# New orders of the loads and of all five engines' steps in a fused cross-attention and FFN kernel

### What does this kernel compute?

```python
def layernorm(x):
    m = mean(x); v = var(x)
    return (x - m) / sqrt(v + 1e-5)

# x, ctx: (16, 128, 1024) float32; 32 query heads, 8 key/value heads, head size 32
Q = layernorm(x) @ Wq + bq        # 1024 x 1024
K = ctx @ Wk + bk                 # 1024 x 256
V = ctx @ Wv + bv                 # 1024 x 256
w = softmax(Q K^T / sqrt(32))     # 4 query heads share one key/value head
x = x + (w V) @ Wo + bo           # 1024 x 1024
h = layernorm(x); h[..., 819:] *= -4
x = x + scale * (h @ kernel)      # kernel: 1024 x 1024 of zeros and ones
```

### What was edited?

The steps are the same, and only who makes which low part differs, with one exchange below. The first kvx piece is loaded ahead of x; the transposes of x on TensorE come second instead of third; the x2 loads come ahead of the last two Wo pieces. GpSimd makes the low parts of kvx piece 6 instead of 4, 5 and 9, and 15 halves of Wq and Wo pieces instead of 18; VectorE makes the others. `pt_out` of unit 15 moves from ScalarE to VectorE, that of unit 13 the other way. ScalarE, VectorE and TensorE start the first softmax unit before the last q_outs of the first half, and the order of the later units, of `pt_out` and of `project` differs. The first 9 and last few lines of TensorE's table and part of its middle are shown; the other four are whole.

```diff
@@ -71,89 +71,88 @@
 SP_STEPS = (
-    ("load_x", 0), ("load_raw", 0), ("load_raw", 1), ("load_raw", 2), ("load_raw", 3), ("load_raw", 4),
-    ("load_raw", 5), ("load_x", 1), ("load_raw", 6), ("load_raw", 7), ("load_raw", 9), ("load_cols",),
-    ("load_raw", 8), ("load_raw", 10), ("load_raw", 11), ("load_raw", 12), ("load_raw", 13), ("load_raw", 14),
-    ("load_raw", 15), ("load_raw", 16), ("load_raw", 17), ("load_raw", 18), ("load_bo",), ("load_raw", 19),
-    ("load_raw", 20), ("load_raw", 21), ("load_raw", 22), ("load_raw", 23), ("load_raw", 24), ("load_x2", 0),
-    ("load_x2", 1), ("store", 0, 0), ("store", 0, 1), ("store", 1, 0), ("store", 1, 1), ("store", 1, 2),)
+    ("load_raw", 0), ("load_x", 0), ("load_raw", 1), ("load_raw", 2), ("load_raw", 3), ("load_raw", 4),
+    ("load_raw", 5), ("load_raw", 6), ("load_x", 1), ("load_raw", 7), ("load_raw", 9), ("load_raw", 8),
+    ("load_raw", 10), ("load_raw", 11), ("load_raw", 12), ("load_cols",), ("load_raw", 13), ("load_raw", 14),
+    ("load_raw", 15), ("load_raw", 16), ("load_raw", 17), ("load_raw", 18), ("load_raw", 19), ("load_bo",),
+    ("load_raw", 20), ("load_raw", 21), ("load_raw", 22), ("load_x2", 0), ("load_x2", 1), ("load_raw", 23),
+    ("load_raw", 24), ("store", 0, 0), ("store", 0, 1), ("store", 1, 0), ("store", 1, 1), ("store", 1, 2),)
 
 POOL_STEPS = (
-    ("inv_std", 0), ("split_lo", 4, 0, 1), ("split_lo", 5, 0, 1), ("inv_std", 1), ("split_lo", 9, 0, 1),
-    ("split_lo", 8, 0, 2), ("scale_consts",), ("split_lo", 12, 1, 2), ("split_lo", 13, 0, 2),
-    ("split_lo", 14, 0, 1), ("split_lo", 15, 1, 2), ("split_lo", 16, 0, 1), ("normalise", 0),
-    ("split_lo", 18, 0, 2), ("normalise", 1), ("split_lo", 18, 1, 2), ("normalise", 2), ("normalise", 3),
-    ("normalise", 4), ("normalise", 5), ("split_lo", 17, 1, 2), ("normalise", 6), ("split_lo", 19, 1, 2),
-    ("load_ffn",), ("normalise", 7), ("normalise", 8), ("split_lo", 20, 0, 2), ("normalise", 9),
-    ("normalise", 10), ("split_lo", 20, 1, 2), ("split_lo", 21, 0, 2), ("normalise", 11), ("normalise", 12),
-    ("normalise", 13), ("split_lo", 23, 1, 2), ("normalise", 14), ("normalise", 15), ("split_lo", 24, 0, 2),
-    ("add_bo", 0), ("split_lo", 24, 1, 2), ("add_bo", 1), ("inv_std", 2), ("inv_std", 3),)
+    ("inv_std", 0), ("split_lo", 6, 0, 1), ("inv_std", 1), ("split_lo", 8, 1, 2), ("split_lo", 11, 1, 2),
+    ("scale_consts",), ("split_lo", 13, 0, 2), ("split_lo", 14, 1, 2), ("split_lo", 13, 1, 2),
+    ("split_lo", 14, 0, 2), ("split_lo", 16, 0, 2), ("split_lo", 15, 1, 2), ("split_lo", 16, 1, 2),
+    ("split_lo", 18, 0, 2), ("normalise", 0), ("normalise", 1), ("split_lo", 19, 1, 2), ("normalise", 2),
+    ("normalise", 3), ("normalise", 4), ("split_lo", 19, 0, 2), ("split_lo", 17, 0, 2), ("normalise", 5),
+    ("normalise", 6), ("normalise", 7), ("split_lo", 18, 1, 2), ("load_ffn",), ("normalise", 8),
+    ("normalise", 9), ("normalise", 10), ("normalise", 11), ("normalise", 12), ("add_bo", 0), ("normalise", 13),
+    ("normalise", 14), ("normalise", 15), ("split_lo", 24, 1, 2), ("add_bo", 1), ("inv_std", 2), ("inv_std", 3),)
 
 ACT_STEPS = (
-    ("split_hi", 0), ("split_hi", 1), ("split_hi", 2), ("split_hi", 3), ("split_hi", 4), ("split_hi", 5),
-    ("split_hi", 6), ("split_hi", 7), ("xt_out", 0), ("split_hi", 9), ("split_hi", 8), ("xt_out", 1),
-    ("split_hi", 10), ("k_out", 0), ("split_hi", 12), ("split_hi", 11), ("k_out", 1), ("split_hi", 13),
-    ("split_hi", 14), ("split_hi", 15), ("q_out", 0, 0), ("q_out", 0, 1), ("split_hi", 16), ("q_out", 0, 2),
-    ("split_hi", 17), ("q_out", 0, 3), ("split_hi", 18), ("exps", 0), ("exps", 1), ("q_out", 1, 0), ("exps", 2),
-    ("q_out", 1, 1), ("split_hi", 20), ("exps", 3), ("exps", 4), ("exps", 5), ("exps", 6), ("split_hi", 19),
-    ("q_out", 1, 2), ("exps", 7), ("y_out", 0), ("exps", 8), ("q_out", 1, 3), ("split_hi", 21), ("pt_out", 5),
-    ("exps", 9), ("exps", 10), ("exps", 11), ("exps", 12), ("y_out", 1), ("split_hi", 24), ("exps", 13),
-    ("exps", 14), ("split_hi", 22), ("split_hi", 23), ("y_out", 2), ("exps", 15), ("pt_out", 14),
-    ("pt_out", 15), ("y_out", 3), ("x2t_out", 0), ("x2t_out", 1),)
+    ("split_hi", 0), ("split_hi", 1), ("split_hi", 2), ("split_hi", 3), ("split_hi", 4), ("xt_out", 0),
+    ("split_hi", 5), ("split_hi", 6), ("split_hi", 7), ("split_hi", 9), ("split_hi", 8), ("xt_out", 1),
+    ("split_hi", 10), ("split_hi", 11), ("split_hi", 12), ("k_out", 0), ("split_hi", 13), ("q_out", 0, 0),
+    ("split_hi", 14), ("q_out", 0, 1), ("k_out", 1), ("split_hi", 16), ("split_hi", 15), ("exps", 0),
+    ("q_out", 0, 2), ("split_hi", 18), ("q_out", 0, 3), ("exps", 1), ("q_out", 1, 0), ("exps", 2),
+    ("split_hi", 19), ("q_out", 1, 1), ("exps", 3), ("exps", 4), ("split_hi", 17), ("exps", 5), ("exps", 6),
+    ("q_out", 1, 2), ("exps", 7), ("y_out", 0), ("split_hi", 20), ("q_out", 1, 3), ("split_hi", 21),
+    ("exps", 8), ("pt_out", 5), ("exps", 9), ("exps", 10), ("exps", 11), ("exps", 12), ("y_out", 1),
+    ("exps", 13), ("split_hi", 23), ("exps", 14), ("exps", 15), ("split_hi", 22), ("y_out", 2),
+    ("split_hi", 24), ("pt_out", 13), ("pt_out", 14), ("y_out", 3), ("x2t_out", 0), ("x2t_out", 1),)
 
 DVE_STEPS = (
-    ("x_stats", 0), ("split_lo", 0, 0, 1), ("split_lo", 1, 0, 1), ("split_lo", 2, 0, 1), ("x_norm", 0),
-    ("split_lo", 3, 0, 1), ("x_stats", 1), ("split_lo", 6, 0, 1), ("split_lo", 7, 0, 1), ("x_norm", 1),
-    ("xt_out", 0), ("xt_out", 1), ("split_lo", 8, 1, 2), ("split_lo", 10, 1, 2), ("split_lo", 10, 0, 2),
-    ("k_copy", 0), ("split_lo", 11, 0, 2), ("split_lo", 12, 0, 2), ("split_lo", 11, 1, 2),
-    ("split_lo", 13, 1, 2), ("k_out", 0), ("q_out", 0, 0), ("k_out", 1), ("q_out", 0, 1),
-    ("split_lo", 15, 0, 2), ("v_out", 0), ("q_out", 0, 2), ("row_max", 0), ("v_out", 1), ("q_out", 0, 3),
-    ("row_max", 1), ("row_max", 2), ("recip", 0), ("q_out", 1, 0), ("k_copy", 1), ("recip", 1), ("row_max", 3),
-    ("q_out", 1, 1), ("pt_out", 0), ("recip", 2), ("row_max", 4), ("row_max", 5), ("recip", 3), ("row_max", 6),
-    ("pt_out", 1), ("recip", 4), ("pt_out", 2), ("recip", 5), ("split_lo", 17, 0, 2), ("pt_out", 3),
-    ("recip", 6), ("row_max", 7), ("pt_out", 4), ("row_max", 8), ("recip", 7), ("q_out", 1, 2), ("y_out", 0),
-    ("split_lo", 19, 0, 2), ("q_out", 1, 3), ("recip", 8), ("row_max", 9), ("row_max", 10), ("pt_out", 6),
-    ("row_max", 11), ("recip", 9), ("pt_out", 7), ("recip", 10), ("row_max", 12), ("row_max", 13),
-    ("recip", 11), ("pt_out", 8), ("recip", 12), ("row_max", 14), ("pt_out", 9), ("y_out", 1), ("pt_out", 10),
-    ("recip", 13), ("split_lo", 21, 1, 2), ("pt_out", 11), ("row_max", 15), ("recip", 14),
-    ("split_lo", 22, 1, 2), ("split_lo", 22, 0, 2), ("pt_out", 12), ("y_out", 2), ("recip", 15),
-    ("split_lo", 23, 0, 2), ("pt_out", 13), ("x2_out", 0, 0), ("y_out", 3), ("x2_out", 0, 1), ("x2_stats", 0),
-    ("x2_norm", 0), ("x2t_out", 0), ("x2_out", 1, 0), ("x2_out", 1, 1), ("x2_stats", 1), ("ffn_out", 0, 0),
-    ("x2_norm", 1), ("x2t_out", 1), ("ffn_out", 0, 1), ("ffn_out", 1, 0), ("ffn_out", 1, 1), ("ffn_out", 1, 2),)
+    ("split_lo", 0, 0, 1), ("x_stats", 0), ("split_lo", 1, 0, 1), ("x_norm", 0), ("split_lo", 2, 0, 1),
+    ("split_lo", 3, 0, 1), ("split_lo", 4, 0, 1), ("xt_out", 0), ("split_lo", 5, 0, 1), ("x_stats", 1),
+    ("split_lo", 7, 0, 1), ("x_norm", 1), ("split_lo", 9, 0, 1), ("split_lo", 8, 0, 2), ("xt_out", 1),
+    ("split_lo", 10, 0, 1), ("split_lo", 11, 0, 2), ("split_lo", 12, 1, 2), ("split_lo", 12, 0, 2),
+    ("k_copy", 0), ("k_out", 0), ("q_out", 0, 0), ("q_out", 0, 1), ("row_max", 0), ("k_out", 1), ("v_out", 0),
+    ("split_lo", 15, 0, 2), ("v_out", 1), ("row_max", 1), ("q_out", 0, 2), ("recip", 0), ("q_out", 0, 3),
+    ("row_max", 2), ("recip", 1), ("q_out", 1, 0), ("row_max", 3), ("row_max", 4), ("pt_out", 0), ("recip", 2),
+    ("row_max", 5), ("q_out", 1, 1), ("k_copy", 1), ("recip", 3), ("recip", 4), ("row_max", 6), ("pt_out", 1),
+    ("pt_out", 2), ("row_max", 7), ("pt_out", 3), ("recip", 5), ("recip", 6), ("row_max", 8), ("q_out", 1, 2),
+    ("split_lo", 17, 1, 2), ("recip", 7), ("y_out", 0), ("row_max", 9), ("pt_out", 4), ("q_out", 1, 3),
+    ("row_max", 10), ("recip", 8), ("split_lo", 20, 1, 2), ("pt_out", 6), ("row_max", 11), ("recip", 9),
+    ("pt_out", 7), ("split_lo", 20, 0, 2), ("recip", 10), ("row_max", 12), ("pt_out", 8), ("recip", 11),
+    ("row_max", 13), ("pt_out", 9), ("recip", 12), ("pt_out", 10), ("row_max", 14), ("y_out", 1),
+    ("pt_out", 11), ("row_max", 15), ("recip", 13), ("pt_out", 12), ("split_lo", 21, 1, 2),
+    ("split_lo", 23, 0, 2), ("recip", 14), ("split_lo", 21, 0, 2), ("y_out", 2), ("split_lo", 22, 1, 2),
+    ("split_lo", 22, 0, 2), ("recip", 15), ("split_lo", 24, 0, 2), ("split_lo", 23, 1, 2), ("pt_out", 15),
+    ("x2_out", 0, 0), ("y_out", 3), ("x2_out", 0, 1), ("x2_stats", 0), ("x2_norm", 0), ("x2t_out", 0),
```

(56 more changed lines are left out.)

### What did one profiled run look like?

The page is one execution under the profiler, slowest core; times in us unless marked ns, Lnnn a source line. Parts: engine busy times, 40 slices in busy tenths (PEclk is TensorE's granted clock), DMA queues, the critical chain, the costliest instruction groups (busy, mean ns, idle before and its releaser), DMA issues.

```text
span 115.5 us, 1930 instructions; the slowest of 8 cores (113.4 to 115.5 us)
## 1 busy us (share of the span) xinstructions
PE 104.7 (91%) x680; PEld 85.6 (74%) x680; DVE 75.0 (65%) x134; ACT 63.0 (55%) x185; POOL 63.0 (55%) x62
## 2 busy tenths in 40 slices
PE   4936899999999789789899899999999999999991
PEld 4925899998999679688868786858885786555460
DVE  0073657959569999599878985999304737766031
ACT  4024739359997935996999599997211003003000
POOL 7722299740439920657897889949999020030000
PEclk9997559999999999999999999999999999999999
DMA  2899999995838099800008999900000000020222
GB/s 54 200 301 287 325 320 298 321 346 166 307 79 321 9 285 255 341 27 0 6 0 308 196 252 373 329 4 0 3 0 0 6 0 0 0 91 0 91 91 91
DMA packets 6233, 17.56 MB, mean 152 GB/s; under 512 B 592, under 2 KB 1104, under 8 KB 6224
## 3 DMA queue, kind: packets, MB, share of 16 engines
q1 hardware_dynamic: 5184, 15.34, 43.1%
q0 software_dynamic: 1040, 2.10, 6.1%
HBM read 15.34 MB, written 1.05 MB: 142 GB/s over the span
## 4 chain that ended last, share of the span: by engine, by line
PE 51%; DVE 18%; ACT 14%; DMA 7%; issue 7%; SPq 1%; DVEq 0%
PE bank L851 19%; PE bank L883 11%; DMA kvx_raw<-kvx 7%; DVE qy L632 7%; ACT pr L516 6%; PE bank L744 5%; PE bank L755 4%; PE bank L821 4%; DVE kpk L605 3%; ACT kpk L499 3%; ACT wq_s L485 3%; PE bank L833 3%; PE bank L806 2%; DVE nb L640 2%; PE bank L769 2%
## 5 line engine op out<-in xcount | busy, mean ns | idle before, releaser
L784 PE MATMUL bank<-xt,wq_s 128*128 128x256 f32 x192 | 26.1, 287 | 1.5 <-DVE qy L632 1.3
L784 PEld LDWEIGHTS bank<-xt,wq_s 128*128 128x128 f32 x192 | 24.0, 191 | 3.1 <-DVE qy L632 1.8
L516 ACT ACTIVATE pr<-bank,nb 128x128 f32<-128x128 f32 x64 | 22.9, 413 | 5.6 <-DVE nb L640 5.6
L440 POOL TENSOR_TENSOR pr<-pr,rsum 128x512 f32<-128x512 f32 x16 | 18.1, 1139 | 9.2 <-DVE rsum L647 9.2
L851 PE MATMUL bank<-wo_a,qy 128*128 128x512 f32 x60 | 16.3, 403 | 0.3 <-issue 0.3
L516 ACT ACTIVATION_READ_ACCUMULATOR pr<-bank,nb 128x1 f32 x64 | 16.2, 253 | 0.0
L428 POOL TENSOR_TENSOR wq_s<-raw,wq_s 128x512 fp32r<-128x512 f32 (+1 forms) x6 | 10.4, 1749 | 8.3 <-ACT wq_s L485 8.3
L883 PE MATMUL bank<-ffn_s,xnt 128*128 128x512 f16 (+2 forms) x80 | 14.4, 337 | 0.0
L851 PEld LDWEIGHTS bank<-wo_a,qy 128*128 128x128 f32 x60 | 10.6, 188 | 2.6 <-issue 0.5
L485 ACT ACTIVATE kvx_s<-kvx_raw 128x768 fp32r<-128x768 f32 (+2 forms) x9 | 7.0, 774 | 10.1 <-DMA kvx_raw<-kvx 9.9
L883 PEld LDWEIGHTS bank<-ffn_s,xnt 128*128 128x128 f16 x80 | 7.1, 98 | 6.8 <-issue 0.5
(11 more groups left out here) (59 smaller groups left out, 173.2 us busy)
## 6 DMA issues: line engine op xcount, KB each, us to landing
raw<-wq SPq DMA_DIRECT2D x8, 512.0 KB, 14.8
raw<-wo SPq DMA_DIRECT2D x8, 512.0 KB, 6.9
kvx_raw<-kvx SPq DMA_DIRECT2D x7, 384.0 KB, 10.2
ffn_s<-ffn_w POOLq DMA_DIRECT2D x1, 2048.0 KB, 13.1
x_raw<-x SPq DMA_DIRECT2D x2, 512.0 KB, 8.1
x<-x SPq DMA_DIRECT2D x2, 512.0 KB, 7.2
out<-x SPq DMA_DIRECT2D x3, 256.0 KB, 2.0
bo_s<-bo SPq DMA_DIRECT2D x1, 512.0 KB, 5.0
```

What stands on the lines that cost most here:

```text
L440: pool.tensor_tensor(pr[n % PR][:, :, :], pr[n % PR][:, :, :], rsum[n % 2][:, :].unsqueeze(2).broadcast_to([P, U4, P]), ALU.mult).then_inc ...
L516: last = act.activation(pr[n % PR][:, u, :], score[n % AHEAD][:, u * P:(u + 1) * P], ACT.Exp, bias=nb[n % AHEAD][:, u:u + 1], accum_out=su ...
L784: last = pe.matmul(q_bank[j][g][:, 0:TOK], wq_s[j][:, k // 2, w_part, k % 2, g * P:(g + 1) * P], xt[:, k, x_part, :], start=k == 0 and (w_ ...
```

### How long did it take before?

| what | before |
|---|---|
| time, median of 3 | 116.8 us |
| the profiled execution | 117.27 us, span 115.5 us on its slowest core (113.4 to 115.5 over the cores) |
| TensorE matmul busy | 104.7 us, 91% |
| VectorE busy | 75.0 us, 65% |
| ScalarE busy | 63.0 us, 55% |
| GpSimd busy | 63.0 us, 55% |
| read from HBM | 15.34 MB |
| mean granted TensorE clock, by core | 0.97 to 1.0 |

### Did it help?

Change in run time: -5.2%.

The kernel after took 110.91 us (110.07 to 111.46, 4 runs) against 116.98 us; the ratio is 0.9477, 95% interval 0.9405 to 0.9549, so it is 5.2% faster. The forecast was 115.3 us.

What follows compares the result with a forecast made beforehand. The prediction took TensorE to bound the kernel almost everywhere, busy 104.7 of 115.5 us. Its sum was 116.8 - 1.0 (start) - 0.8 (softmax) + 0.3 (VectorE) = 115.3 us, 8 times in 10 between 113.4 and 117.9.

Steps and rivals of the forecast that it cites:

- The change can only win back TensorE's gaps: Whole kernel: no matmul added or removed, so only TensorE's gaps can be won, 3.1 us at the start and 3.3 us later.
- 3.3 us of idle time of TensorE from 36 to 75 us: Softmax stage: TensorE's gaps of 2.12 + 0.44 + 0.76 us, of which the change should fill part.
- the first row maximum and exps that stand earlier: Softmax stage: standing before the last two q_outs of the first half, they start the chain sooner and save 0.8 us.
- VectorE's 12.09 busy us of 14: From 36 to 50 us: VectorE's busy time before the change, read beside the 3.8 us of low parts it takes over.
- VectorE's added work: Middle of the kernel: VectorE takes low parts from GpSimd, 3.8 us of work, counted as 0.3 us lost.
- The relief of GpSimd: Middle of the kernel: giving up two kvx low parts and three halves frees 7.2 us on GpSimd.
- the earlier first kvx piece and the transposes put second: Start: the piece lands some 1.7 us sooner and transposes fill TensorE's wait for chunk 1; 1.0 us saved by the third chunk.
- The rival of a slower kernel: Start and early scores: transposes hold up TensorE's queue, scores wait on VectorE; costs 1.5 us, 118.3 us; chance of slower 0.28.

### Why the prediction missed the size of the gain

**The main cause.** The kernel is 5.2% faster because the new order of the softmax stage keeps ScalarE and TensorE supplied at the same time, and most of that comes only from the order as a whole. The order was cut in three: the start (to the last kv chunk), the lead-in (the q steps and the first four softmax units) and the late part (everything behind). With the old start and the new lead-in and late part together the kernel took 111.73 us, 0.957 of before. The lead-in alone gave 0.994, the late part alone 0.986; by themselves they would add up to 2.0%, and they give 4.3%. The profiles say the same: from the first q step to the last matmul the cores take 86.5 us before (median), 85.3 with the lead-in alone, 84.9 with the late part alone, and 81.3 with both. In the stretch from 36 to 75 us ScalarE is busy 32.6 of 39 us before, 35.7 with the lead-in alone, 33.0 with the late part alone, and 37.7 with both.

**How the parts need each other.** In the old order the first exp starts at 44.0 us; the new lead-in starts it near 38 us. But with the old late order the last exp then starts at 76.6 us instead of 79.5, as ScalarE waits again for row maxima (2.5 us in all). With the new late order alone, the late first exp holds back everything behind it. With both, the exps run from 38.1 to 72.4 us in the kernel after, and ScalarE's wait for row maxima falls from 5.6 to 0.3 us. That the two need each other is shown by the runs; which single step of the late order does it was not tried. Whether ScalarE or TensorE is the last limit of the new stage is open too, since both are full from 50 to 62 us. One stall that the late order removes was seen, in one profile. With the new start and lead-in but the old late order, ScalarE waited on five of eight cores 1.6 to 2.6 us for the load of a Wo piece whose high part stood ahead of the fourth unit's exps, TensorE stood 2.5 to 3.5 us, and in that wait or right behind it its clock fell to half. These five cores took 85.8 to 88.1 us from the first q step to the last matmul, the other three 85.0 to 85.2.

**"The change can only win back TensorE's gaps" was right; what was counted of them was not.** The prediction saw 3.3 us of idle time of TensorE from 36 to 75 us and took 0.8 us of it, for the first row maximum and exps that stand earlier. That is the step that failed, and in three ways. Of the 3.3 us, 3.1 were won back, not 0.8. It gave the new order of the later units no term at all, and without that order the new lead-in was worth 0.7 us. That this is near the 0.8 us that the prediction gave the earlier first exps is luck, for no row stood behind the 0.8. And 3.3 us was not all that TensorE had lost: busy time counts a matmul until its modelled end (groups of six are listed with 0.88 us and give way to the next after 0.72), so short delays between groups vanish in it. Measured from start to start, TensorE lost 6.9 us from the first q step to the transposes of x2 in the kernel before, and 2.1 us after. The stage gave 5.5 us on the slowest core (from the first q step to the last matmul 81.1 us instead of 86.6), seven times the 0.8: 3.1 us from visible idle time, 2.4 us from what no idle time showed.

**What the prediction did not ask is what ScalarE waits for.** It read VectorE's 12.09 busy us of 14, and took 0.3 us off the gain for VectorE's added work. VectorE is busier after (79.7 us instead of 75.0), and nothing shows a cost. The waits name the trouble: in the kernel before the exps wait 5.6 us for row maxima. VectorE has no idle time there from 33.5 to 47.0 us, but most of what it does first could wait: the first row maximum starts 4.9 us after its scores, behind k_out of the second half, two q_outs, a low part and a v_out, and in the kernel after 0.7 us after them. The first scores themselves start 3.35 us sooner, by TensorE's own new table, and ScalarE, which came to its first exp only at 41.5 us before, comes to it at 38.1 us. The Trainium skill, page Perfetto Trace Analysis, section Optimization Strategy, says to find the gaps of the engine one optimises and to trace each to the semaphore that it waits for and the instruction that updates it. The trace bears that out here: the 5.6 us of ScalarE led to the order of VectorE, and the busy shares did not.

**The relief of GpSimd was worth little.** The prediction counted 7.2 us freed on GpSimd (measured: 63.0 us busy before, 56.8 after) and gave it no term of its own in the sum, and that held: with five halves of low parts handed back to GpSimd the kernel still took 111.26 us, 0.956 of before, against 0.948 with overlapping intervals.

**The start came sooner as forecast, but that alone was worth nothing.** The prediction gave 1.0 us, counted at the third kv chunk, to the earlier first kvx piece and the transposes put second. The third chunk starts 1.9 us sooner in the median of the cores (13.2 us instead of 15.1), but later chunks wait for their low parts, and the q steps on the slowest core 1.2 us for x transposed; they begin 1.2 us sooner on that core and 0.85 us in the median. And with the new start alone the kernel took 117.29 us, 0.7% more than the kernel before beside it: the earlier q steps ran into low parts and q_outs that were not ready. In front of the new stage the same start may be worth up to about 1% (0.948 against 0.957 without it, intervals overlapping).

**The clock is not what made the difference.** The slowest core before has its clock at half from 10.1 to 17.0 us, after a wait of TensorE of 1.79 us that ended at 8.71 us, and the slowest after has it at no time. That can only touch the time to the first q step, which is 26.45 us on that core and 24.4 us on core 2, whose clock was full; from the first q step on the two take the same, 86.6 and 86.5 us. So the clock and the scatter of the loads together are worth at most 2 us of the slowest core; they are not told apart here. With the new start alone every core's mean clock was 0.985 or more in the profiled execution, and the kernel was no faster. With the old start and the new softmax stage one core's mean clock was 0.969 and the kernel still took 0.957 of before.

**The rival of a slower kernel did not come.** The prediction feared that the transposes put second would hold up TensorE's queue and that early scores would wait on VectorE. The transposes did wait 0.87 us for x_norm on the slowest core, but the third kv chunk still came sooner, and scores waited 0.2 us in all for q_out.

### What carries over to other kernels?

In a kernel of in-order step tables, ask of each engine what it waits for in the stage, also of an engine that is only 80% busy. A wait that repeats behind another engine's queue is an order to change, and here that was worth more than the busiest engine's visible idle time. Judge two parts of a pipelined schedule together; starting a chain sooner and keeping it fed paid 0.6% and 1.4% alone and 4.3% together. For what the busiest engine can win back, measure from start to start against its unheld pace, since busy times swallow short waits. And look in every table for a step that waits for a load ahead of one that others wait for.

### What did the runs show of the hardware?

A VectorE instruction took three times as long beside one of GpSimd. x_norm of the second batch takes 0.81 us in the kernel after, and on the seven other cores before, where GpSimd's low part starts behind it. On core 1 before, the two overlap, and it takes 2.48 us:

```profile
20.02 2.48 DVE L590 TENSOR_SCALAR x_raw<-x_raw,mv,rstd_q 128x1024 f32<-128x1024 f32 x1 [0.79 <-POOL rstd_q L418]
```

```profile
20.11 1.85 POOL L428 TENSOR_TENSOR kvx_s<-kvx_raw,kvx_s 128x768 fp32r<-128x768 f32 x1
```

GpSimd's instruction takes its usual 1.85 us; VectorE's takes 0.18 us less than the sum of both, 0.81 + 1.85. The Trainium skill, page SBUF — State Buffer, section SBUF: two separate sides, tells of one port pair that the two engines share under an exclusive lock (VectorE in some kinds of instruction only): whichever starts first gets it for its whole instruction, and the other waits. The near sum agrees with that in part only. The VectorE instruction is recorded 0.09 us ahead of GpSimd's and still ends last, at 22.50 us against 21.96, so which of the two had the lock can't be told from the recorded starts; and it ends 0.54 us behind GpSimd's, less than the 0.81 us that it takes alone.

TensorE's clock can fall to half in the middle of the softmax stage. With the new start and lead-in and the old late order, the five cores on which TensorE waited 2.5 to 3.5 us near 50 us had the clock at half for 3.4 to 6.9 us from then on, and the three on which it waited 0.8 to 0.9 us kept it full. The two cores with 6.8 and 6.9 us at half took 88.1 and 87.8 us from the first q step to the last matmul, the longer wait included, against 85.0 to 85.2 on the three with the full clock.
